# Queries and keys in strips of 32 partitions, and scores and maxima in turn, in two causal softmax layers

## The chip, the cores and the metric

The kernel runs on one core of one Trainium2 chip. It is one program of four transformer layers over the same activations, and the metric is the device time of one execution in microseconds: the median of the runs of a kernel. The engines are named as in the profile: PE is TensorE (the matrix products; PEld are its weight loads), DVE is VectorE, ACT is ScalarE, POOL is GpSimd and SP is SyncE.

## The reference, cut to what matters

Eight sequences of 512 tokens with 128 features go through four layers; each adds attention times a gated feed-forward part to its input. The change lies in layers 1 and 3, whose attention is causal softmax with 16 heads of 8 features. Layer 3 also adds a power-law decay to the scores.

```python
    x = L0_attn_x                                   # (8, 512, 128)
    ...
    def _L1_attn_ref(x, qkv_w, qkv_b, out_w, out_b):
        qkv = (x @ qkv_w + qkv_b).reshape(b, s, 3, h, hd)      # h = 16, hd = 8
        q, k, v = (qkv[:, :, 0], qkv[:, :, 1], qkv[:, :, 2])
        logits = jnp.einsum('bqhd,bkhd->bhqk', q, k)
        logits = jnp.where(causal_mask, -jnp.inf, logits) * scale
        att = jax.nn.softmax(logits, axis=-1)
        out = jnp.einsum('bhqk,bkhd->bqhd', att, v).reshape(b, s, d)
        return out @ out_w + out_b
    ...
    def _L3_attn_ref(x, Wq, bq, Wk, bk, Wv, bv, Wo, bo):
        scores = jnp.einsum('bhnd,bhmd->bhnm', Q, K) / jnp.sqrt(jnp.float32(dk))
        scores = scores + power_law_mask(N, DECAY_SCALE)[None, None]
        attn = jax.nn.softmax(scores, axis=-1)
        out = jnp.einsum('bhnm,bhmd->bhnd', attn, V)
        return out @ Wo + bo
    ...
    xn = _layernorm(x, axis=-1)
    s = _L1_attn_ref(xn, ...)
    g = _silu(_L1_ffn_ref(xn, ...))
    x = x + s * g
```

## The kernel before, in words

`softmax_layer` builds layers 1 and 3 alike. It writes one instruction list per engine by hand; semaphores order the engines against each other, and within an engine the written order is the order of work. A block is one sequence (B = 8), a group is four heads, and `body(b, ...)` goes through the 16 heads of a block. It is called with the block before, the current one and the next as parts, since work of three blocks meets in it; six of the eight blocks are one hardware loop.

For each head two sets of products of queries and keys are made. The first (`max_scores`, L1032, with its masks L1037) has queries as rows, for the maximum of each query over its keys: 512, 384, 256 and 256 columns for four blocks of 128 queries, in three parts. DVE reduces each part (`neg_maxima`, L826) to negated maxima. The second (`scores`, L1059, with causal masks L1074 in layer 1, or decay products L1066 and L1069 in layer 3) has keys as rows; ACT takes its exponentials (L563), and the products with the values (`times_values`, L1091) use those. The maxima run five heads ahead of the scores (AHEAD).

The three parts of the maxima, and everything else that passes through in between (new queries and keys, the transposed maxima, new tokens, new values, the attention output), share three PSUM banks in turn. `turns()` lists the order, and `turn()` makes PE wait until the bank's last user has been read. The scores have three banks of their own, and the products with the values two.

The hi and lo halves of queries and keys (a value rounded to the product's format, and the rest) stand in three copies of 32 partitions, four heads' 8 features in each; rows 96 to 111 of the keys are ones, and those of the queries hold the negated maxima. So a product over all rows would mix four heads. POOL therefore makes a masked copy of the queries for each head (`masked` L438, `masked_max` L447), and each product uses 96 or 112 to 128 rows. When a group's maxima are ready, PE transposes them (`transpose_max`, L1046) and ACT copies them beneath the queries (`max_to_sbuf`, L542).

The products with the values of a group are four visits (n = 0 to 3, one ahead of each of four heads' ends), each with four column strips of 32, one for each head.

## Time and profile before

| | us |
|---|---|
| median of 3 runs | 2647.44 (2641.88 to 2649.79) |
| profiled execution | 2649.08 |
| its span, from first to last instruction | 2647.3 |
| one block of layer 1, of layer 3 | 62.29, 75.84 |

The span's instructions are 47074. The profile gives for each engine the time in which it was busy, and for each instruction what the engine waited for before it. Layer 1's attention runs from about 700 to 1215 us of the span, layer 3's from about 1830 to 2450; layer 0 lies before, layer 2 in between, and the expert products of either softmax layer follow its attention. A row of a timeline merges instructions of one line that follow each other, as x4 says; its second number runs to the modelled end of the last one, so that it overlaps the next row, and the distance between the starts of two rows is what a row cost PE.

### The profile page before, as it was taken

The page shows a single profiled execution, that of the slowest core. Times are in us where ns is not written, and L with a number is a line of the kernel's source. Part 1 is how long each engine was busy: PE and PEld are TensorE (multiplying, and loading weights), DVE is VectorE, ACT ScalarE, POOL GpSimd, SP SyncE. Part 2 cuts the span into 40 slices and gives each one's busy share as a digit, 9 for nine tenths or more (in the row PEclk, how much of TensorE's full clock was granted, in tenths as well). Part 3 has the DMA queues.
Part 4 walks back from the last instruction along what each step waited for, and adds up shares of the span by engine and source line. Part 5 has one row for each costly group of instructions (what it writes and reads, how often), then busy time and mean ns, then how long its engine had stood idle before and what let it go on. Part 6 is the DMA issues. An engine that isn't in the chain of part 4 may idle for free. (4 is left out here: it accounts for less than half of the span.)

```text
span 2647.3 us, 47074 instructions
## 1 busy us (share of the span) xinstructions
PE 2162.0 (82%) x13742; PEld 1677.8 (63%) x13743; DVE 1613.9 (61%) x3399; ACT 1077.6 (41%) x2211; POOL 1005.6 (38%) x1101
## 2 busy tenths in 40 slices
PE   3888888877689988999964787856999999999994
PEld 2556555555566666667963565645777777777994
DVE  5777877777556565564456777776545555544444
ACT  2333333333155555555542323221444444444663
POOL 3222232332245544543543343432343434342444
PEclk9999899888599999999986887775999999999997
DMA  7100000001000000001230000010000000000223
GB/s 253 58 0 0 0 0 0 0 0 44 35 10 10 11 9 9 9 12 57 74 109 14 0 0 0 0 52 34 9 10 7 9 7 8 7 9 19 64 69 124
DMA packets 43013, 75.62 MB, mean 29 GB/s; under 512 B 8950, under 2 KB 32502, under 8 KB 41974
## 3 DMA queue, kind: packets, MB, share of 16 engines
q1 hardware_dynamic: 29500, 52.71, 6.0%
q0 software_dynamic: 9216, 19.94, 2.3%
q10 hardware_dynamic: 4224, 2.10, 0.3%
q8 instruction: 33, 0.54, 0.1%
q14 instruction: 40, 0.33, 0.0%
HBM read 52.70 MB, written 35.00 MB: 33 GB/s over the span
## 5 line engine op out<-in xcount | busy, mean ns | idle before, releaser
L826 DVE TENSOR_REDUCE neg_max<-psum 128x1 f32<-128x512 f32 (+3 forms) x1024 | 430.7, 483 | 394.6 <-PE psum L1037 394.3
L563 ACT ACTIVATE probs<-psum 128x384 f32<-128x384 f32 (+1 forms) x768 | 348.7, 527 | 279.1 <-PE psum L1069 171.4
L447 POOL TENSOR_SCALAR qm<-q,head_mask 16x512 fp32r<-16x512 f32 x256 | 175.6, 697 | 546.6 <-ACT q L542 297.0
L1032 PE MATMUL psum<-k,qm 96*128 96x256 f32 (+2 forms) x1024 | 238.0, 349 | 34.0 <-DVE neg_max L826 19.8
L494 POOL DMA_INDIRECT y_rows<-probs,to_row x160 | 154.8, 968 | 194.9 <-ACT probs L632 166.9
L1059 PE MATMUL psum<-qm,k 128*128 128x256 f32 (+2 forms) x1024 | 226.3, 343 | 0.3 <-ACT probs L563 0.3
L438 POOL TENSOR_SCALAR qm<-q,head_mask 96x512 fp32r<-96x512 f32 x256 | 178.5, 701 | 104.3 <-DVE q L795 90.4
L1032 PEld LDWEIGHTS psum<-k,qm 96*128 96x128 f32 x1024 | 176.5, 195 | 62.3 <-issue 20.2
L1059 PEld LDWEIGHTS psum<-qm,k 128*128 128x128 f32 x1024 | 176.3, 191 | 49.4 <-issue 24.2
L1091 PE MATMUL psum<-probs,vs 128*32 128x512 f32 (+3 forms) x2048 | 190.3, 445 | 0.0
L1524 ACT ACTIVATE silu<-psum 128x512 f32<-128x512 f32 x136 | 81.2, 597 | 228.3 <-PE psum L165 226.6
L1207 PE MATMUL psum<-wdn,probs 128*128 x1280 | 162.5, 275 | 0.0
L163 PE MATMUL psum<-xnT_hi,wup_hi 128*128 128x512 f32 x272 | 149.9, 551 | 12.4 <-DVE hid_raw L1650 12.4
L1066 PE MATMUL psum<-decay_hi,ident_r 128*128 128x256 f32 (+2 forms) x512 | 160.0, 323 | 0.0
L1717 PE MATMUL psum<-hid,wdn 128*128 128x512 f32 x272 | 147.4, 625 | 13.9 <-DVE hid L1659 13.9
L1069 PE MATMUL psum<-decay_lo,ident_r 128*128 128x256 f32 (+2 forms) x512 | 153.9, 323 | 0.0
L1207 PEld LDWEIGHTS psum<-wdn,probs 128*128 128x128 f32 x1280 | 152.8, 192 | 0.0
L1650 DVE TENSOR_TENSOR hid_raw<-psum,silu 128x512 f32<-128x512 f32 x128 | 88.4, 691 | 86.9 <-PE psum L165 86.7
L454 POOL DMA_INDIRECT sorted<-tok,place x128 | 129.2, 1009 | 30.0 <-issue 29.1
L1294 POOL TENSOR_SCALAR u_hi<-u 128x1152 fp32r<-128x1152 f32 x64 | 81.1, 1268 | 131.4 <-DVE u L1320 121.3
L1329 POOL TENSOR_TENSOR u_lo<-u,u_hi 128x1152 fp32r<-128x1152 f32 x48 | 126.6, 2637 | 3.3
L1384 PE MATMUL psum<-u_hi,upto 128*128 128x384 f32 x192 | 78.5, 409 | 46.7 <-POOL u_lo L1329 32.3
(266 smaller groups left out, 4968.1 us busy)
## 6 DMA issues: line engine op xcount, KB each, us to landing
xs<-sorted SPq DMA_DIRECT2D x84, 144.0 KB
probs<-y_rows SPq DMA_DIRECT2D x32, 256.0 KB, 4.1
wup<-l_wup SPq DMA_DIRECT2D x2, 2048.0 KB, 7.8
wdn<-l_wdn SPq DMA_DIRECT2D x2, 2048.0 KB, 7.7
y_rows<-probs,to_row POOLq DMA_INDIRECT x160, 2.2
stage<-l_wup SPq DMA_DIRECT2D x17, 128.0 KB, 2.2
x_res<-L_attn_x ACTq DMA_DIRECT2D x8, 256.0 KB, 6.4
sorted<-tok,place POOLq DMA_INDIRECT x128, 2.3
```

Source lines behind the costliest of these rows:

```text
L163: pe.matmul(out, w_hi, m["xnT_hi"][:, :], start=True, stop=False)
L438: pool.tensor_scalar(qm[0:96, h % QM, :], q4[0:96, gr, :].bitcast(F32), g["head_mask"][0:96, h:h + 1], 1.0, ALU.mult, ALU.mult).then_inc(s ...
L447: pool.tensor_scalar(qm[96:112, h % QM, :], q4[96:112, gr, :].bitcast(F32), g["head_mask"][96:112, h:h + 1], 1.0, ALU.mult, ALU.mult).then ...
L494: pool.indirect_dma_start(y_rows[:, :], bass.IndirectOffsetOnAxis(to_row[:, u, h:h + 1], 0), y_sb[:, u, h, :], None).then_inc(y_out[u].sem ...
L563: act.activation(probs[:, h % RH, at:at + n], bank[c][:, lo:lo + n], ACT.Exp, scale=float(HD) ** -0.5).then_inc(s["probs"].sem, 1)
L826: dve.tensor_reduce(neg_max[:, i, 96 + h:97 + h], src[:, lo:lo + n], AX.X, ALU.max, negate=True).then_inc(s["neg_max"].sem, 1)
L1032: pe.matmul(out[:, lo:lo + n], qm[0:96, h % QM, i * P:(i + 1) * P], k4[0:96, gr, 0:n], start=lo == 0, stop=False, skip_group_check=True)
L1059: pe.matmul(bank[c][:, lo:lo + n], k4[:, gr, kb * P:(kb + 1) * P], qm[:, h % QM, T - n:T], start=lo == 0, stop=False, skip_group_check=True)
L1066: pe.matmul(bank[c][:, lo:lo + n], g["ident_r"][:, :], g["decay_hi"][:, at:at + n], start=False, stop=False, skip_group_check=True)
L1069: last = pe.matmul(bank[c][:, lo:lo + n], g["ident_r"][:, :], g["decay_lo"][:, at:at + n], start=False, stop=True, skip_group_check=True)
L1091: last = pe.matmul(bank[6 + gr % 2][32 * j:32 * j + 32, q0:T], vs[:, gr % 2, kb, j, :], probs[:, (4 * gr + j) % RH, at:at + T - q0], start ...
L1207: last = pe.matmul(out, hid[u % 2][:, c, h * P:(h + 1) * P], wdn[:, bass.ds(e, 1), c * D:(c + 1) * D] .rearrange("p a c -> p (a c)"), star ...
```

## The change

Queries and keys are laid out anew: head j of a group has partitions 32j to 32j+31, with its 8 features three times (hi, lo and hi for one, hi, hi and lo for the other, by `bqk_low` and `is_low`) and in row 24 the negated maximum against a one. A product of one head then reads 24 or 32 rows and needs no mask over the heads: POOL's copies `masked` and `masked_max` and the tile `qm` go. ACT makes the part to subtract over all 128 partitions, and DVE the result over all 128. The transposed maxima are added to the queries by DVE straight from PSUM (`subtract_max`), where ACT copied them.

`scores` and `max_scores` become `scores_maxima`: a score product of head h and a maxima product of head h+5, which lie in neighbouring strips, are issued in turn, then all score masks (layer 3: decay products), then the maxima masks. `times_values` issues a group's four visits together, after heads 1, 5, 9 and 13. Other pieces move to other heads: the outputs' transposes to heads 3, 7, 11 and 15, the attention output from head 9 to 6. POOL's loop now holds only the scatters of tokens, eight for a block in a row, and `block_in`.

```diff
+            def subtract_max(k, gr, ahead):
+                dve.wait_ge(s["maxT"].sem, s["maxT"].now(k, gr + 1))
+                dve.tensor_tensor(q4[:, gr, :], q4[:, gr, :].bitcast(F32),
+                                  bank[turn_bank("maxT", ahead, gr, 0)][:, :], ALU.add)\
+                    .then_inc(s["max_t"].sem, 1)
...
             def queries_keys_lo(k, gr, ahead):
                 for a in range(2):
...
+                    dve.scalar_tensor_tensor(out=(k4 if a else q4)[:, gr, :],
+                                             in0=bank[turn_bank("qk", ahead, gr, a)][:, :],
+                                             scalar=bqk[:, a, gr:gr + 1],
+                                             in1=low_part[:, a, :].bitcast(F32), op0=ALU.add,
                                              op1=ALU.subtract).then_inc(s["qk_lo"].sem, 1)
...
+            def scores_maxima(b, h, parts):
+                prev, cur, nxt = parts
+                ahead, g2 = divmod(h + AHEAD, H)
+                k, gr, gr2 = b + ahead, h // 4, g2 // 4
+                nxt_max = cur if ahead == 0 else nxt
+                rows = slice(32 * (h % 4), 32 * (h % 4) + 32)
+                rows2 = slice(32 * (g2 % 4), 32 * (g2 % 4) + KQ)
...
+                for (c, kb, lo, n), (part, i, lo2, n2) in zip(blocks, pieces):
+                    if cur:
+                        if kb != 2:
+                            pe.wait_ge(s["probs"].sem, s["probs"].now(b, 3 * (h - 1) + c + 1))
+                        pe.matmul(bank[c][:, lo:lo + n], k4[rows, gr, kb * P:(kb + 1) * P],
+                                  q4[rows, gr, T - n:T], start=lo == 0, stop=False,
+                                  skip_group_check=True)
+                    if nxt_max:
+                        if part not in outs:
+                            outs[part] = turn(b, parts, "max", ahead, g2, part)
+                        n2 = max(n2, 256)
+                        pe.matmul(outs[part][:, lo2:lo2 + n2], q4[rows2, gr2, i * P:(i + 1) * P],
+                                  k4[rows2, gr2, 0:n2], start=lo2 == 0, stop=False,
+                                  skip_group_check=True)
+                for c, kb, lo, n in blocks if cur else ():
...
+                for part, i, lo2, n2 in pieces if nxt_max else ():
+                    last = pe.matmul(outs[part][:, lo2 + i * P:lo2 + (i + 1) * P],
+                                     g["ident_bf"][:, :], g["causal_q"][:, :], start=False,
+                                     stop=True, skip_group_check=True)
+                    if i != 1:
+                        last.then_inc(s["max_ps"].sem, 1)
...
             def body(b, *parts):
                 prev, cur, nxt = parts
                 for h in range(H):
-                    if cur:
-                        scores(b, h)
-                    if cur if hh < H else nxt:
-                        max_scores(b + hh // H, hh % H, hh // H, parts)
-                    if h < 4 and prev:
-                        times_values(b - 1, 3, h)
-                    if h >= 4 and cur:
-                        times_values(b, h // 4 - 1, h % 4)
...
+                    scores_maxima(b, h, parts)
+                    if h == 1 and prev:
+                        times_values(b - 1, 3)
+                    if h in (5, 9, 13) and cur:
+                        times_values(b, h // 4 - 1)
```

PE in a block of layer 1, before: one head's scores with their masks, the maxima of the head five ahead with theirs, one visit to the values.

```order
L1059 MATMUL psum<-qm,k_1 128x512
L1059 MATMUL psum<-qm,k_1 128x384
L1059 MATMUL psum<-qm,k_1 128x256 x2
L1074 MATMUL psum<-causal_k,ident_bf 128x128 x4
L1032 MATMUL psum<-k_1,qm 128x512
L1032 MATMUL psum<-k_1,qm 128x384
L1032 MATMUL psum<-k_1,qm 128x256 x2
L1037 MATMUL psum<-causal_q,ident_bf 128x128 x4
L1091 MATMUL psum<-probs,vs 32x384 x4
```

PE after the change, the same place: L1009 are score products (L1031 their masks), L1016 maxima products (L1037 theirs).

```order
L1009 MATMUL psum<-q_1,k_1 128x512
L1016 MATMUL psum<-k_1,q_1 128x512
L1009 MATMUL psum<-q_1,k_1 128x384
L1016 MATMUL psum<-k_1,q_1 128x384
L1009 MATMUL psum<-q_1,k_1 128x256
L1016 MATMUL psum<-k_1,q_1 128x256
L1009 MATMUL psum<-q_1,k_1 128x256
L1016 MATMUL psum<-k_1,q_1 128x256
L1031 MATMUL psum<-causal_k,ident_bf 128x128 x4
L1037 MATMUL psum<-causal_q,ident_bf 128x128 x4
```

The maxima products stood behind the head's scores and score masks; now each stands between two score products, and the score masks stand behind all of them. PE after the change, between two heads, at the end of head 9 of a block: the four visits to the values (L1053).

```order
L1037 MATMUL psum<-causal_q,ident_bf 128x128 x4
L1053 MATMUL psum<-probs,vs 32x512 x4
L1053 MATMUL psum<-probs,vs 32x384 x4
L1053 MATMUL psum<-probs,vs 32x128 x4
L1053 MATMUL psum<-probs,vs 32x256 x4
L1009 MATMUL psum<-q_1,k_1 128x512
```

A visit stood behind each head; now four stand behind one head, and the heads between them have none. DVE after the change, around a group's transposed maxima: L781 are the reductions, L752 is the subtraction, L789 and L793 normalise an output.

```order
L781 TENSOR_REDUCE neg_max<-psum 128x1 x8
L752 TENSOR_TENSOR q_1<-q_1,psum 128x512
L781 TENSOR_REDUCE neg_max<-psum 128x1 x4
L789 RECIPROCAL den<-psum 128x16
L793 TENSOR_TENSOR o_tok<-psum,den 128x4x32
L781 TENSOR_REDUCE neg_max<-psum 128x1 x4
```

L752 is new on DVE; before, reductions followed each other here and ACT did the copy.

## Rows read from the trace of the kernel before

**Rows 1.** The page, busy time, share of the span and instructions of each engine

```profile
PE 2162.0 (82%) x13742; PEld 1677.8 (63%) x13743; DVE 1613.9 (61%) x3399; ACT 1077.6 (41%) x2211; POOL 1005.6 (38%) x1101
```

**Rows 2.** Busy time by stretch, one block of layer 1 and of layer 3

```profile
core 0: us, PE busy (x) PEld busy (x) DVE busy (x) ACT busy (x) POOL busy (x), PEclk, DMA share, GB/s
1009.41:1071.70 62.29, 55.94 (x464) 40.42 (x464) 37.75 (x87) 33.05 (x67) 30.61 (x41) 1.00 0.03 9
2106.70:2182.54 75.84, 70.79 (x529) 55.86 (x529) 38.28 (x87) 33.16 (x67) 30.78 (x41) 1.00 0.02 8
```

**Rows 3.** Groups by line and shape, layer 1: busy us, mean ns | idle before

```profile
L826 DVE TENSOR_REDUCE neg_max<-psum 128x1 f32<-128x512 f32 x120 | 82.9, 691 | 138.0 <-PE psum L1037 137.7
```

**Rows 4.** Timeline, one group of layer 1: start us, us, instruction [idle before <-releaser]

```profile
1007.67 1.68 DVE L826 TENSOR_REDUCE neg_max<-psum 128x1 f32<-128x512 f32 x4 [0.24 <-PE psum L1037]
...
1009.41 0.65 PE L1046 MATMUL psum<-ident,neg_max 128*112 128x128 f32 x4 [1.25 <-DVE neg_max L826]
...
1009.82 0.88 PE L1059 MATMUL psum<-qm,k 128*128 128x512 f32 x4
1010.10 0.59 ACT L542 ACTIVATE q<-psum 16x512 fp32r<-16x512 f32 x1 [2.00 <-PE psum L1046]
...
1010.55 0.40 PE L1074 MATMUL psum<-causal_k,ident_bf 128*128 128x128 bf16 x4
...
1010.75 0.89 PE L1032 MATMUL psum<-k,qm 96*128 96x512 f32 x4
...
1011.48 0.40 PE L1037 MATMUL psum<-causal_q,ident_bf 128*128 128x128 bf16 x4
1011.75 1.68 DVE L826 TENSOR_REDUCE neg_max<-psum 128x1 f32<-128x512 f32 x4 [2.39 <-PE psum L1037]
...
1011.81 0.64 PE L1091 MATMUL psum<-probs,vs 128*32 128x256 f32 x8
...
1012.38 0.92 PE L1059 MATMUL psum<-qm,k 128*128 128x512 f32 x4
...
1014.40 1.07 PE L1091 MATMUL psum<-probs,vs 128*32 128x512 f32 x8
...
1015.40 0.50 PE L1001 MATMUL psum<-xnT_hi,wqk_hi 128*128 128x512 f32 x1
...
1018.70 0.50 PE L1032 MATMUL psum<-k,qm 96*128 96x256 f32 x2 [0.32 <-DVE k L795]
...
1020.65 1.06 PE L1016 MATMUL psum<-wv,xnT 128*128 128x128 f32 x8
...
1021.83 0.69 DVE L804 TENSOR_TENSOR v_f<-psum,bv 128x512 f32<-128x512 f32 x1 [0.35 <-PE psum L1016]
```

**Rows 5.** Timeline, decay products of one head of layer 3

```profile
2102.74 0.40 PE L1066 MATMUL psum<-decay_hi,ident_r 128*128 128x512 f32 x1
...
2103.80 0.28 PE L1066 MATMUL psum<-decay_hi,ident_r 128*128 128x256 f32 x1
...
2103.92 0.28 PE L1069 MATMUL psum<-decay_lo,ident_r 128*128 128x256 f32 x1
...
2104.03 0.81 PE L1032 MATMUL psum<-k,qm 96*128 96x512 f32 x4
```

**Rows 6.** Timeline, start of layer 1, a step without products with values

```profile
721.68 0.65 PE L1037 MATMUL psum<-causal_q,ident_bf 128*128 128x128 bf16 x4
...
723.79 0.30 PEld L1032 LDWEIGHTS psum<-k,qm 96*128 96x128 f32 x2 [0.34 <-DVE neg_max L826]
...
724.13 0.40 PE L1037 MATMUL psum<-causal_q,ident_bf 128*128 128x128 bf16 x4
```

**Rows 7.** Timeline of PE near 1104 us, layer 1

```profile
1102.12 0.50 PE L1032 MATMUL psum<-k,qm 96*128 96x256 f32 x2 [0.34 <-DVE k L795]
...
1104.47 1.08 PE L1046 MATMUL psum<-ident,neg_max 128*112 128x128 f32 x4 [1.25 <-DVE neg_max L826]
...
1108.13 0.40 PE L1037 MATMUL psum<-causal_q,ident_bf 128*128 128x128 bf16 x4
```

More of the change, by code:

```diff
@@ L459, in _ @@
             block_in(0)
-            for h in range(MASK_AHEAD):
-                masked(0, h)
-            pool.wait_ge(s["qm"].sem, s["qm"].now(0, MASK_AHEAD))
-            for h in range(4):
-                masked_max(0, h)
-            pool.wait_ge(s["qm_max"].sem, s["qm_max"].now(0, 4))
             pool.wait_ge(route, PLACED)
@@ L468, in _ @@
             for b in range(B):
[L469 to L486 removed]
+                if b < B - 1:
+                    block_in(b + 1)
+                for i in range(NB):
+                    scatter(b * NB + i)
+                pool.wait_ge(scattered, 16 * 2 * NB * (b + 1))
             with pool.Fori(0, TILES // RING) as it:
@@ L857, in body @@
                         neg_maxima(b + hh // H, hh % H, hh // H)
+                    if h % 4 == 2 and (cur if h < 14 else nxt):
+                        gr = h // 4 + 1
+                        subtract_max(b + gr // 4, gr % 4, gr // 4)
                     if h % 4 == 0 and cur:
@@ L1045, in transpose_max @@
                 for i in range(NB):
-                    last = pe.transpose(out[0:112, i * P:(i + 1) * P], neg_max[:, i, :],
+                    last = pe.transpose(out[:, i * P:(i + 1) * P], neg_max[:, i, :],
                                         g["ident"][:, :])
                 last.then_inc(s["maxT"].sem, 1)
-            def scores(b, h):
-                gr = h // 4
-                pe.wait_ge(s["qm_max"].sem, s["qm_max"].now(b, h + 1))
-                blocks = [(0, 0, 0, T), (1, 1, 0, T - P), (2, 3, 0, 256), (2, 2, 256, 256)]
-                for c, kb, lo, n in blocks:
-                    if kb != 2:
-                        pe.wait_ge(s["probs"].sem, s["probs"].now(b, 3 * (h - 1) + c + 1))
-                    pe.matmul(bank[c][:, lo:lo + n], k4[:, gr, kb * P:(kb + 1) * P],
-                              qm[:, h % QM, T - n:T], start=lo == 0, stop=False,
-                              skip_group_check=True)
-                for c, kb, lo, n in blocks:
+            def scores_maxima(b, h, parts):
[5 more added lines that the diff above has]
+                rows2 = slice(32 * (g2 % 4), 32 * (g2 % 4) + KQ)
+                if cur and h % 4 == 0:
+                    pe.wait_ge(s["max_t"].sem, s["max_t"].now(b, gr + 1))
+                if nxt_max and g2 % 4 == 0:
+                    pe.wait_ge(s["qk_lo"].sem, s["qk_lo"].now(k, 2 * gr2 + 2))
+                blocks = [(0, 0, 0, T), (1, 1, 0, T - P), (2, 3, 0, 256), (2, 2, 256, 256)]
+                pieces = [(part, *x) for part, xs in enumerate(MAX_PARTS) for x in xs]
+                outs = {}
+                for (c, kb, lo, n), (part, i, lo2, n2) in zip(blocks, pieces):
[13 more added lines that the diff above has]
+                for c, kb, lo, n in blocks if cur else ():
@@ L2232, in lay_out, with biases @@
     r = {"L0_attn_x": a["L0_attn_x"].reshape(B * T, D)}
+    p_row = np.arange(P)
     def four(w):
-        return np.tile(w.reshape(D, 4, 1, 32), (1, 1, 4, 1)).reshape(D, 4, P)
+        x = np.zeros((D, 4, 4, 4, HD), np.float32)
+        x[:, :, :, :3, :] = w.reshape(D, 4, 4, 1, HD)
+        return x.reshape(D, 4, P)
+    copy = p_row // HD % 4
+    low = np.stack([copy == 1, copy == 2], 1).astype(np.float32)
+    def biases(q, k):
+        x = np.stack([four(np.broadcast_to(v, (D, D)))[0].T for v in (q, k)], 1)
+        x[KQ::32, 1, :] = 1.0
+        parts = x.reshape(4, 4, HD, 2, 4)
+        lows = np.zeros_like(parts)
+        lows[:, 1, :, 0, :], lows[:, 2, :, 1, :] = parts[:, 1, :, 0, :], parts[:, 2, :, 1, :]
+        return {"bqk": c(x), "bqk_low": c(lows.reshape(P, 2, 4)), "is_low": c(low)}
     def rows(v):
@@ L2251, in lay_out @@
     r["l1_wqk"] = c(np.stack([four(qkv[:, :D]), four(qkv[:, D:2 * D])], 1).reshape(D, -1))
-    r["l1_bqk"] = c(np.stack([four(np.broadcast_to(v, (D, D)))[0].T
-                              for v in (bias[:D], bias[D:2 * D])], 1))
+    r.update({f"l1_{n}": v for n, v in biases(bias[:D], bias[D:2 * D]).items()})
     r["l1_wv"] = c(qkv[:, 2 * D:])
```

174 lines of the change are left out of this document (52 added, 122 removed).

## The prediction, made before the changed kernel had run

> **What bounds the kernel now.** The page comes first: TensorE (PE) is busy for 82% of the span, VectorE (DVE) for 61% [rows 1]. That mean hides the stages, so next comes the view of busy time by stretch, over exactly one block (16 heads) of either softmax layer. PE is busy for 55.94 of 62.29 us in layer 1 and for 70.79 of 75.84 us in layer 3, at full granted clock; DVE for 61% and 50% [rows 2]. Read that far, PE is the bound and its products are what a change has to shorten. The timeline of one group of heads says where PE still stands: 1.25 us ahead of the transposed maxima and 0.32 us behind the making of new queries and keys, both for DVE [rows 4].
>
> Those waits are the visible end of a chain that runs through every head. I call the time from one head's maxima masks (L1037) to the next head's masks a step. DVE starts 0.27 us after the first mask product (1011.48, 1011.75) and needs 1.68 us for the head's four reductions; PE goes on 0.06 us behind the last of them (1007.67 plus 1.68 is 1009.35, PE at 1009.41) [rows 4]. The first reduction, of 512 columns, takes 0.69 us [rows 3]. So of the three banks that the maxima use, the first is free 0.27+0.69+0.06 = 1.02 us after the masks began and the last 0.27+1.68+0.06 = 2.01 us after. The kernel before pays little for this, because between two heads' maxima PE has a whole head of scores (0.73 us of products, 0.20 us of masks) and a quarter of the products with the values to do. How little room is left shows in the one kind of step without such a quarter, at the start of layer 1: 721.68 to 724.13, 2.45 us, and even there PE waited 0.34 us for the reductions [rows 6].
>
> **The change part by part.** POOL's masked copies go. None of the waits of rows 4 to 7 was ended by POOL, so this gives nothing. The scatters that POOL now issues together are waited for only by the attention output one block later: nothing. The queries and keys are rounded over 128 partitions instead of 96 and 32 with the same 512 columns; the nearest row for 128 partitions is the 0.69 us of L804 [rows 4], no longer than what it replaces: nothing, and at most a few hundredths.
>
> Values at once. A visit of 256 columns takes 0.57 us (1011.81 to 1012.38) and one of 512 columns 1.00 us (1014.40 to 1015.40) [rows 4], so 256 columns cost 0.43 us and a visit 0.14 us besides. The four masks ahead of a visit last 0.33 us (1011.48 to 1011.81), but 0.20 us ahead of full-height products (1010.55 to 1010.75): 0.13 us to enter. Three visits in four disappear, 3 x 0.27 = 0.8 us a group; what stays is 1280 columns, 2.15+0.14 = 2.29 us, now in one piece.
>
> Strips. Scores and maxima of one head each are 1408 columns, 0.73 us [rows 4]; at best the two run beside each other in 0.64 us. The trace of before has no product on 32 rows, so the two ends are: beside each other, as the four column strips of the values do, or one after the other as now. I take the former. Changing between strips and full height costs a seam each way; the nearest rows are the 0.13 us on entering column strips and the 0.14 us of a visit [rows 4]. I take 0.13, between 0 and twice that.
>
> But what hid the chain is now in front of it. The second score product stands in PE's order behind the first maxima product, and that one waits for its bank; the score masks (layer 3: the decay products) come only after the last maxima product, which waits for the last bank. From that bank on, PE owes two products of 256 columns (0.12 us each: 2103.80, 2103.92 [rows 5]), a seam of 0.13 and the score masks of 0.20: 0.56 us. Step by step, for a block of layer 1:
> - heads 0, 3, 7, 11, nothing added: 2.01+0.56 = 2.57, four times 10.3.
> - heads 5, 9, values: 0.33+2.29, then no bank is waited for: seam 0.13, pairs 0.64, seam 0.13, masks 0.20: 3.7, twice 7.4.
> - heads 2, 10, 14, transposed maxima: PE has nothing left to do until 2.01. The next engine starts 0.69 us after the transposes do (1009.41, 1010.10 [rows 4]); it was ACT with 0.59 us and is DVE with 0.69. The bank of the transposes is the next head's last: 2.01+0.69+0.69+0.06+0.56 = 4.0, three times 12.0.
> - head 6, the same with the attention output's addition (0.69) behind it on DVE, and one product of 384 columns (0.17) after that: 4.9.
> - heads 8, 12, 15, queries and keys: they can start at 1.02, and from their start to the bank that DVE gives back are 3.30 us (1015.40 to 1018.70 [rows 4]), of which before hid 1.5 under the scores: 1.02+3.30+0.56 = 4.9, three times 14.6.
> - head 1, values, then queries and keys: 2.62+3.30+0.56 = 6.5.
> - head 13, values, then the new value rows, whose addition starts 1.18 us after their products and takes 0.69 (1020.65, 1021.83 [rows 4]): 2.62+1.18+0.69+0.06+0.56 = 5.1.
> - head 4, the new tokens, with two ACT copies of 0.6 as in L542: 3.4.
>
> That is 64.2 us against 62.3, +1.9. In layer 3 the decays, 1.29 us (2102.74 to 2104.03 [rows 5]), stand in the place of the 0.20: 64.2 + 16 x 1.09 = 81.7 against 75.8, +5.9, since there before had hidden almost the whole chain under them. With 7.5 full blocks a layer (the first and the last lack a part): 7.5 x 7.8 = +59 us. So the products get shorter and the waits take more than that.
>
> The Trainium skill's page "TensorEngine Tiling (Array Packing)" (section "PSUM Bottleneck") speaks against this change too: tiling speeds up TensorE, not the emptying of PSUM, which may become the bottleneck. The 2.45 us step agrees.
>
> **The clock.** In the blocks shown PE is granted 1.00, the 2.4 GHz level [rows 2]. At two places of sixteen blocks (near 916 and 1104 us) products run at the 1.2 GHz level: the transposes take 1.08 instead of 0.65 us, and from them to the next masks are 3.66 us (1104.47 to 1108.13) instead of 2.07, 1.59 lost. PE had idled 0.34 and 1.25 us in the 2.7 us ahead of that [rows 7]. After the change PE idles more than that in the steps with transposes, in those with queries and keys, and nearly so in the empty ones, some 12 a block. The lower end is nothing, the upper 8 falls a block at 1.3 us (part of the loss fills waits), 156 us. I take two a block, nearest to what the row shows for a like place: 2 x 1.3 x 15 = +40 us.
>
> The sum: +59 +40 = +99 us. The profiled execution took 2649.08 us around a span of 2647.3; the median of the runs is 2647.44, so the same step leads to 2746 us.
>
> **Rivals.**
> - *One after the other.* The strips don't run beside each other. The value steps lose 0.64 us each (four a block), the others 0.1: 3.5 x 15 = 52 us more, 2798 us. For it: no row of before shows row strips. Against: the column strips do run together. On this the skill's "TensorE: Matmul & The Clock Gate" (Part 3, "The mechanism") says that weight loads overlap with a running product only where the row group differs; by that each strip would also wait for its own loads, and the time would lie between 2746 and 2798. No run here shows it.
> - *The clock falls at nearly every such place*: 2647+59+156 = 2862 us. For it: the rows at 1104; against: most such places of before pass without a fall.
> - *PE stays the bound* (faster). Products decide, as 90% and 93% busy say: 0.68 us a head and 3.2 us of visits a block, 14 us x 15 = 212, 2435 us if all of it comes, about 2540 if half does. It decides if the reductions are out of the way by the time a head's second product is due, that is if a step without added work takes under 2.1 us. Against: 2.45 us with a wait in it, on fewer dependences.
> - *It cancels.* Seams cost nothing (2.5 us a block, 37 us less), the pairs hide a little more, no clock is lost: 2647 us, give or take 8.
>
> **How the numbers follow.** Forecast 0.45, one after the other 0.22, clock 0.10, PE stays the bound 0.15, cancelled 0.08. Differences under 0.3% (8 us) can't be told from no change here: faster 0.15, within 0.08, slower 0.77. The range leaves out most of the fast rival and the far part of the clock's: 2640 to 2850 us. The forecast's own range, from free seams without clock loss to twice the seams with it, is 2669 to 2783.
>
> **What would show it.** Right: PE less busy in a block (near 65 to 70% of it), with its idle time ahead of the maxima products and ahead of the transposes put down to DVE's reductions, about 1 us a head in all and 1.7 us at each transpose; empty steps of about 2.6 us in layer 1 and 3.7 in layer 3; blocks of 64 and 82 us plus the clock's part; values of 2.3 us in one piece; a granted clock under 0.97 in layer 1. Wrong: blocks under 62 and 75 us, or empty steps near 2 us, which would mean that the chain is shorter than its rows; score and maxima products of a pair that start a full product apart would show the second rival.

## The result, and the profile after

The changed kernel takes 2883.97 us (median of 4 runs, 2865.69 to 2887.89) against 2648.61 us of the kernel before beside it: 1.088 times as long, 95% interval 1.083 to 1.093. The forecast was 2746 us in 2640 to 2850. The sign was right; of +235 us it had +99. Medians here and below are of fast executions; one of the six of e24 below, 3228.78 us at a granted clock of 0.62, is left out.

Two lines of the page of the changed kernel: busy time and instructions of each engine, as [rows 1], and the granted clock in 40 equal slices of the span, in tenths; last the same line of the kernel before.

```profile
PE 2321.8 (81%) x13742; PEld 1708.8 (59%) x13743; DVE 1630.8 (57%) x3463; ACT 1056.0 (37%) x2147; POOL 636.5 (22%) x585
...
PEclk9999999985677787768986878858998988988997
...
PEclk9999899888599999999986887775999999999997
```

PE has the same 13,742 products, busy 160 us longer. POOL lost 369 us of work, and that gave nothing (e10 below, which lacks it too, takes as long as the kernel before). The new thing is the clock: where layer 1 begins (slice 10 here, 11 before) both have 5 tenths, but behind that the kernel before has 9 in layer 1 and the changed one 6 to 8 (slices 11 to 18).

Busy time of each engine in one block of 16 heads of layer 1 and of layer 3, changed kernel, columns as in [rows 2]:

```profile
1116.40:1191.50 75.10, 64.57 (x464) 41.92 (x464) 39.88 (x91) 31.37 (x63) 16.02 (x17) 0.80 0.08 24
2252.10:2342.00 89.90, 78.59 (x528) 55.94 (x528) 39.74 (x91) 32.09 (x63) 8.41 (x9) 0.91 0.02 7
```

The blocks grew from 62.29 to 75.10 and from 75.84 to 89.90 us, and the granted clock in them fell from 1.00 to 0.80 and 0.91. Where the clock is up, the steps are nearly as forecast. The timeline of PE and DVE in the changed kernel, head 5 of a block of layer 1 (start us, us, instruction, idle before):

```profile
1126.39 0.39 PE L1037 MATMUL psum<-causal_q,ident_bf 128*128 128x128 bf16 x4
...
1126.65 1.68 DVE L781 TENSOR_REDUCE neg_max<-psum 128x1 f32<-128x512 f32 x4 [0.25 <-PE psum L1037]
1126.71 2.36 PE L1053 MATMUL psum<-probs,vs 128*32 128x512 f32 x32
...
1129.00 0.49 PE L1009 MATMUL psum<-q,k 32*128 32x512 f32 x1
1129.01 0.49 PE L1016 MATMUL psum<-k,q 24*128 24x512 f32 x1
...
1129.34 0.33 PE L1009 MATMUL psum<-q,k 32*128 32x384 f32 x1
1129.34 0.33 PE L1016 MATMUL psum<-k,q 24*128 24x384 f32 x1
...
1129.84 0.40 PE L1031 MATMUL psum<-causal_k,ident_bf 128*128 128x128 bf16 x4
...
1130.08 0.39 PE L1037 MATMUL psum<-causal_q,ident_bf 128*128 128x128 bf16 x4
...
1131.08 1.16 PE L1081 MATMUL psum<-wo,o_T 128*128 128x128 f32 x8 [0.62 <-DVE neg_max L781]
```

The values take 1129.00 less 1126.71, 2.29 us, the forecast's number; the two products of a pair start 0 to 10 ns apart, so strips do run beside each other; the pairs and one seam take 0.84 us (forecast 0.77); from mask to mask (1126.39, 1130.08) are 3.69 us (forecast 3.7). Some 7 us earlier in the same block, a group's transposed maxima (L982), then from head 3's masks to head 4's, with the transposes of an output (L1063) in the wait for DVE:

```profile
1116.43 0.66 PE L982 MATMUL psum<-ident,neg_max 128*128 128x128 f32 x4 [1.61 <-DVE neg_max L781]
...
1118.99 0.63 PE L1037 MATMUL psum<-causal_q,ident_bf 128*128 128x128 bf16 x4
1119.34 1.69 DVE L781 TENSOR_REDUCE neg_max<-psum 128x1 f32<-128x512 f32 x4 [1.53 <-PE psum L1037]
1119.42 1.06 PE L1063 MATMUL psum<-ident,u_sb 128*128 128x128 f32 x4
1120.41 0.79 PE L1009 MATMUL psum<-q,k 32*128 32x512 f32 x1
1120.41 0.79 PE L1016 MATMUL psum<-k,q 24*128 24x512 f32 x1
...
1121.00 0.52 PE L1009 MATMUL psum<-q,k 32*128 32x384 f32 x1
...
1121.88 0.61 PE L1031 MATMUL psum<-causal_k,ident_bf 128*128 128x128 bf16 x4
...
1122.29 0.63 PE L1037 MATMUL psum<-causal_q,ident_bf 128*128 128x128 bf16 x4
```

In head 3's step the 512-column products last 0.79 instead of 0.49 us and the next pair comes 0.59 us later (1120.41, 1121.00) instead of 0.34: the 1.2 GHz level. It begins behind the 1.61 us for which PE waited ahead of the transposes, a place that the forecast named, but it lasts through the whole step, although PE waits nowhere from 1116.43 to 1122.29. The step takes 1122.29 less 1118.99, 3.30 us, instead of the 2.66 of its like (heads 7 and 11) at the full level. So what the forecast lacked is mostly the clock, and the question for the experiments is what lowers it and what keeps it low.

### The profile page after: what moved, and what is told of

Read it like the earlier page. It is cut to its first block and busy times, and to the rows that moved or that the text cites. A ratio compares the mean times of both kernels' runs of the same rounds, so it can differ in the third digit from the quotient of the medians.

```text
span 2882.0 us, 45580 instructions
## 1 busy us (share of the span) xinstructions
PE 2321.8 (81%) x13742; PEld 1708.8 (59%) x13743; DVE 1630.8 (57%) x3463; ACT 1056.0 (37%) x2147; POOL 636.5 (22%) x585
## 5 line engine op out<-in xcount | busy, mean ns | idle before, releaser
L781 DVE TENSOR_REDUCE neg_max<-psum 128x1 f32<-128x512 f32 (+3 forms) x1024 | 431.3, 484 | 478.8 <-PE psum L1037 478.8
L1016 PE MATMUL psum<-k,q 24*128 24x256 f32 (+2 forms) x1024 | 349.4, 429 | 86.2 <-DVE k L743 24.3
L1009 PE MATMUL psum<-q,k 32*128 32x256 f32 (+2 forms) x1024 | 348.4, 426 | 1.8 <-ACT probs L516 1.6
L1016 PEld LDWEIGHTS psum<-k,q 24*128 24x128 f32 x1024 | 191.3, 215 | 171.5 <-DVE neg_max L781 46.7
L1009 PEld LDWEIGHTS psum<-q,k 32*128 32x128 f32 x1024 | 199.5, 214 | 84.5 <-issue 63.1
L430 POOL TENSOR_SCALAR xn_b<-tok 128x512 f32<-128x512 f32 x16 | 12.2, 764 | 875.3 <-PE psum L968 804.7
L1023 PE MATMUL psum<-decay_hi,ident_r 128*128 128x256 f32 (+2 forms) x512 | 194.0, 387 | 0.0
L1053 PE MATMUL psum<-probs,vs 128*32 128x512 f32 (+3 forms) x2048 | 190.6, 523 | 0.0
L1026 PE MATMUL psum<-decay_lo,ident_r 128*128 128x256 f32 (+2 forms) x512 | 177.6, 363 | 0.0
L494 ACT ACTIVATE low_part<-psum,bqk_low,is_low 128x512 fp32r<-128x512 f32 x128 | 95.9, 777 | 198.8 <-PE psum L961 198.7
L1287 POOL TENSOR_TENSOR u_lo<-u,u_hi 128x1152 fp32r<-128x1152 f32 x48 | 127.1, 2647 | 3.3
L1037 PE MATMUL psum<-causal_q,ident_bf 128*128 128x128 bf16 x1024 | 124.5, 257 | 0.0
L1023 PEld LDWEIGHTS psum<-decay_hi,ident_r 128*128 128x128 f32 x512 | 109.7, 214 | 24.8 <-issue 2.5
```

Of the source, the lines that this page charges most:

```text
L781: dve.tensor_reduce(neg_max[:, i, 32 * (h % 4) + KQ:32 * (h % 4) + KQ + 1], src[:, lo:lo + n], AX.X, ALU.max, negate=True).then_inc(s["neg ...
L1009: pe.matmul(bank[c][:, lo:lo + n], k4[rows, gr, kb * P:(kb + 1) * P], q4[rows, gr, T - n:T], start=lo == 0, stop=False, skip_group_check=True)
L1016: pe.matmul(outs[part][:, lo2:lo2 + n2], q4[rows2, gr2, i * P:(i + 1) * P], k4[rows2, gr2, 0:n2], start=lo2 == 0, stop=False, skip_group_c ...
L1023: pe.matmul(bank[c][:, lo:lo + n], g["ident_r"][:, :], g["decay_hi"][:, at:at + n], start=False, stop=False, skip_group_check=True)
L1026: last = pe.matmul(bank[c][:, lo:lo + n], g["ident_r"][:, :], g["decay_lo"][:, at:at + n], start=False, stop=True, skip_group_check=True)
L1037: last = pe.matmul(outs[part][:, lo2 + i * P:lo2 + (i + 1) * P], g["ident_bf"][:, :], g["causal_q"][:, :], start=False, stop=True, skip_gr ...
```

## The experiments

Theory A, the prediction's: PE's waits for DVE let the clock fall. Theory B: the products on 32 and 24 of the array's 128 rows let it fall, however busy PE is. Theory C: something else that came with the strips. "Ratio" is against the kernel before, run beside it, with its 95% interval.

### The change taken apart

**e1_sequence_at_once**: strips and values at once, but a head's scores with their masks first, then the maxima, as before.

```diff
-                for (c, kb, lo, n), (part, i, lo2, n2) in zip(blocks, pieces):   # score, maxima, score, ...
+                for c, kb, lo, n in blocks if cur else ():                       # scores, then their masks,
...
+                for part, i, lo2, n2 in pieces if nxt_max else ():               # then the maxima
```

> The changed kernel with its strips and its values at once, but the products in the order of the kernel before: the four score products and their masks, then the four maxima products and their masks. Theory A (maxima products between the score products put their bank waits, which DVE ends, ahead of the next scores; PE idles in every step, and its clock falls to 1.2 GHz): the score products again cover DVE, a block of layer 1 takes 62 to 66 us at a granted clock of 0.95 or more, 2640 to 2760 us in all. Theory B (products on 32 rows, or the values in one piece, lower the clock by themselves): clock 0.8 to 0.9 as in the changed kernel, 2800 us or more.

**e3_strips_only**: e1 and, beside it, the values in four visits, with the outputs and the attention output at the heads of before; of the change the strips are left and the layout that they need. The line that matters:

```diff
-                    if h in (5, 9, 13) and cur:
-                        times_values(b, h // 4 - 1)
+                    if h >= 4 and cur:
+                        times_values(b, h // 4 - 1, h % 4)
```

> Strips alone: 32-row products, but in sequence as before, and the values in four visits as before; ACT's and POOL's masking work stays gone. Theory A: PE is bound as before, 2600 to 2680 us at a granted clock of 0.98 in the softmax layers. Theory B (32-row products lower the clock by themselves): 2760 us or more, clock under 0.93 there.

**e2_turns_spread**: the same edit of the values, with the products in turn.

> The changed kernel with strips and products in turn, but the values in four visits, one a head, where the kernel before has them. Theory A: a visit of some 0.57 us falls into the wait for the banks, so that four bare steps and one long one become five like ones; the idle time of PE goes down, blocks of layer 1 of 62 to 68 us, 2650 to 2780 us. If the values at once are not part of the loss: 2850 to 2900 us as the changed kernel. Theory B (the 32-row products): 2800 us or more, with a low clock although PE waits less.

**e9_mask_each_pair**: the changed kernel, each maxima mask behind its pair.

```diff
-                for part, i, lo2, n2 in pieces if nxt_max else ():               # behind the score masks
+                    if nxt_max:                                                  # in the loop over the pairs
                         last = pe.matmul(outs[part][:, lo2 + i * P:lo2 + (i + 1) * P],
                                          g["ident_bf"][:, :], g["causal_q"][:, :], ...
```

> The changed kernel with one thing moved: each maxima mask is issued right behind its pair of products, so that DVE can start its first reduction some 0.7 us (layer 1) or 1.7 us (layer 3) earlier and the banks come free one by one. Theory A: the chain through DVE gets shorter than PE's own work, PE idles less and keeps its clock: blocks of layer 1 of 56 to 64 us, 2480 to 2680 us. Theory B: the 32-row products are still there, so the clock stays at 0.8 to 0.9 and the time at 2780 us or more.

Measured: e1 3122.86 us (ratio 1.178, 1.174 to 1.182), e3 3192.04 (1.206, 1.201 to 1.211), e2 2818.91 (1.065, 1.060 to 1.070), e9 2891.52 (1.090, 1.085 to 1.096). Theory A, waits alone, falls with e3: it has the order of before, waits no more than before, and is the slowest of all. The strips alone cost 21%. Issuing the products in turn takes 239 us off (3123 to 2884), or 373 with the values spread (3192 to 2819); spreading the values takes 65 us off in turn (2884 to 2819) and costs 69 in sequence (3123 to 3192). Stretches of 300 us of layer 1, e3 first, then e9, columns as in [rows 2]:

```profile
900.00:1200.00 300.00, 284.75 (x1503) 178.46 (x1503) 129.78 (x295) 102.19 (x206) 25.06 (x27) 0.68 0.02 6
```

```profile
900.00:1200.00 300.00, 290.10 (x1634) 161.19 (x1634) 145.61 (x319) 110.65 (x223) 41.09 (x44) 0.69 0.04 12
```

PE is busy for 95% and 97%, more than the 90% of [rows 2], at a clock of 0.68 and 0.69. e9 did what it was meant to (PE waits less, busy 86% of the span instead of 81%) and gained nothing in all. From its first score mask to its last, layer 1 takes 662 us against the changed kernel's 600, at a clock of 0.69 against 0.78 (900 to 1200 us); from the first decay product to the last, layer 3 takes 665 against 708, at 0.98 against 0.89 (2100 to 2400 us). What layer 3 gained, the clock took back in layer 1. The timeline of PE in e3:

```profile
1003.11 0.77 PE L982 MATMUL psum<-ident,neg_max 128*128 128x128 f32 x4 [1.26 <-DVE neg_max L781]
1003.81 1.54 PE L1005 MATMUL psum<-q,k 32*128 32x512 f32 x4
1005.28 0.61 PE L1020 MATMUL psum<-causal_k,ident_bf 128*128 128x128 bf16 x4
1005.82 1.54 PE L1031 MATMUL psum<-k,q 24*128 24x512 f32 x4
1007.29 0.61 PE L1035 MATMUL psum<-causal_q,ident_bf 128*128 128x128 bf16 x4
1007.83 1.08 PE L1050 MATMUL psum<-probs,vs 128*32 128x256 f32 x8
...
1022.26 1.54 PE L1005 MATMUL psum<-q,k 32*128 32x512 f32 x4
```

This fall begins behind a wait of 1.26 us; the kernel before has the same wait (1.25 us in [rows 4]) and goes on at the full level. Then PE has no idle time for nearly 20 us, and every set of 1408 columns takes 1.47 us from start to start (1003.81, 1005.28; 0.73 in [rows 4]): the 1.2 GHz level all along, though PE never waits. In e1 the level also falls with no wait ahead of it:

```profile
1083.61 0.39 PE L960 MATMUL psum<-xnT_hi,wqk_lo 128*128 128x512 f32 x1
...
1084.17 0.90 PE L1005 MATMUL psum<-q,k 32*128 32x512 f32 x4
...
1085.33 1.06 PE L1031 MATMUL psum<-k,q 24*128 24x512 f32 x4
...
1086.65 1.31 PE L1005 MATMUL psum<-q,k 32*128 32x512 f32 x4
...
1088.43 1.54 PE L1031 MATMUL psum<-k,q 24*128 24x512 f32 x4
```

From 1077.23 to 1092 us PE is never idle here. The level rises at about 1083.4 us, during six full-row products that make new queries and keys (L959 to L961, from 1081.82 on), and is down again at 1087 us, after one head's scores and maxima and part of the next head's scores.

The Trainium skill's page "TensorE: Matmul & The Clock Gate" (Part 1, "What's actually happening") says that the gate follows how busy TensorE has recently been. Taken as the busy share of a profile, this case disagrees: 95% busy had 0.68 (e3) and 90% busy had 1.00 ([rows 2]).

### Only the rows

**e10_strips_128_rows** and **e11_strips_64_rows** change the partitions of both operands in e3 and nothing else but the scale of the exponentials (1e-4):

```diff
-                rows = slice(32 * (h % 4), 32 * (h % 4) + 32)
-                rows2 = slice(32 * (g2 % 4), 32 * (g2 % 4) + KQ)
+                rows = slice(0, P)         # e11: the half of 64 rows that holds the head's strip
+                rows2 = slice(0, P)
```

> The kernel of e3_strips_only with one thing changed: its score and maxima products take all 128 rows instead of the 32 or 24 of one head, so each sums four heads (the exponentials' scale is made small, so that they stay finite); columns, order, waits and every other engine's work are those of e3. Theory B (products that feed few of the array's rows let the clock fall, however busy PE is): the clock comes back to 0.97 or more in the softmax layers, and the time to 2600 to 2700 us. Rival C (the new projections, ACT's low_part or POOL's missing work make e3 slow, not the rows): 3150 us or more as e3.

> As e10_strips_128_rows, but 64 rows, so each product sums two heads. Theory B says that it lies between e3 (3192 us) and e10, with a clock between theirs; 2750 to 3000 us if the clock follows the rows gradually, 2600 to 2700 us if 64 rows are as good as 128. Rival C: 3150 us or more.

**e18_before_32_rows** is the mirror of e10, the kernel before with fewer rows (the operands of the two products, shortened; the scale as in e10):

```diff
-        qm[0:96, h % QM, i * P:(i + 1) * P], k4[0:96, gr, 0:n]
+        qm[0:32, h % QM, i * P:(i + 1) * P], k4[0:32, gr, 0:n]
...
-        k4[:, gr, kb * P:(kb + 1) * P], qm[:, h % QM, T - n:T]
+        k4[0:32, gr, kb * P:(kb + 1) * P], qm[0:32, h % QM, T - n:T]
```

> The kernel before, with nothing moved: only its score and maxima products are cut to rows 0 to 31 of their 128 and 96 (the parts of the sum on the other rows are left out; the exponentials' scale is small). Theory B (rows): the clock falls to 0.65 to 0.75 in the softmax layers and the time goes to 3100 to 3250 us, as e3. Rival C (something else of the strips kernels): 2640 to 2660 us, no change.

Measured: e10 2645.57 us (0.999, 0.998 to 1.000), e11 3029.84 (1.145, 1.140 to 1.149), e18 3137.00 (1.188, 1.181 to 1.195). Stretches of layer 1 of e10, e11 and e18:

```profile
900.00:1150.00 250.00, 226.02 (x1840) 162.34 (x1840) 157.00 (x361) 121.88 (x251) 32.74 (x35) 0.99 0.04 12
```

```profile
900.00:1200.00 300.00, 284.73 (x1504) 178.28 (x1502) 130.18 (x297) 103.03 (x206) 28.72 (x32) 0.68 0.02 6
```

```profile
900.00:1200.00 300.00, 282.44 (x1637) 175.91 (x1630) 132.18 (x309) 117.33 (x238) 106.43 (x143) 0.76 0.02 7
```

The same columns in the same order take 546 us longer on 32 and 24 rows than on 128, and the kernel before loses 489 us when only its rows are cut. Theory C falls with both. So does the scale as a cause, since e10 has it and keeps 0.99. Nor is it the change from strip to strip: e18 uses rows 0 to 31 for every head. Mean length of the 512-column products, e3 and then e10, groups by line and shape at 900 to 1100 us (busy us, mean ns, idle before):

```profile
L1005 PE MATMUL psum<-q,k 32*128 32x512 f32 x35 | 22.4, 640 | 0.0
```

```profile
L1005 PE MATMUL psum<-q,k 128*128 128x512 f32 x50 | 23.6, 472 | 0.0
```

It isn't the data: of the 96 rows that the kernel before multiplies for the maxima, 72 are masked to zero, and it keeps its clock with 24 rows of data, where e3 with as many loses it. It is the rows that the instruction addresses. The expectation for e11 missed: 64 rows in sequence help nothing in layer 1 (0.68, as e3) and only part of the way in layer 3 (0.88 from 2100 to 2400 us, e3 0.66, e10 1.00), so the time is 30 us above the range.

### How much is left for the waits

**e12_turns_64_rows**: the changed kernel, with a pair that fills the array. **e22_turns_128_rows**: the same with full rows, so that a pair runs one after the other.

```diff
-                rows = slice(32 * (h % 4), 32 * (h % 4) + 32)
-                rows2 = slice(32 * (g2 % 4), 32 * (g2 % 4) + KQ)
+                rows = slice(0, 64)        # e22: slice(0, P)
+                rows2 = slice(64, P)       # e22: slice(0, P)
```

> The changed kernel, with its turns and its values at once, but the score products take rows 0 to 63 and the maxima products rows 64 to 127, so that a pair side by side fills the array (each sums two heads, not those of the reference; the exponentials' scale is small). Theory B: clock 0.97 or more in the softmax layers, blocks at the sums of the full-clock steps, 66 to 68 us in layer 1 and 83 to 86 us in layer 3, 2740 to 2800 us in all. Theory A (PE's waits for DVE let the clock fall, whatever the rows): 2850 to 2900 us as the changed kernel.

> The changed kernel, its turns and its values at once, but each product on all 128 rows (sums of four heads, the exponentials' scale small), so that the two of a pair cannot run beside each other. It has the prediction's chain through DVE and its waits, with the rows of before. Theory A (waits lower the clock): a clock under 0.95 in the softmax layers. Theory B: 0.97 or more there; the step is the chain of the prediction with products one after the other, 2700 to 2820 us (the prediction's rival had 2798 us).

Measured: e12 2794.17 us (1.054, 1.052 to 1.056), e22 2753.97 (1.039, 1.037 to 1.041). Stretches of layers 1 and 3 of e12, and one block of each layer of e22:

```profile
900.00:1200.00 300.00, 251.37 (x1978) 165.75 (x1975) 169.91 (x388) 133.04 (x269) 32.86 (x35) 0.87 0.03 10
2100.00:2400.00 300.00, 259.64 (x1846) 183.39 (x1845) 138.03 (x317) 109.52 (x220) 41.27 (x44) 0.97 0.04 12
```

```profile
1049.00:1116.50 67.50, 56.85 (x464) 40.65 (x464) 39.73 (x91) 31.18 (x63) 16.07 (x17) 1.00 0.08 26
2132.00:2216.50 84.50, 73.87 (x528) 56.14 (x528) 39.72 (x91) 31.17 (x63) 8.40 (x9) 1.00 0.02 7
```

With full rows the prediction's chain is there without the clock: e22 waits as the chain says and its blocks keep 1.00. That it ends 8 us from the forecast is luck. The forecast has 40 us for the clock, which e22 does not lose, and pairs side by side, where those of e22 run one after the other; with the rival's 52 us for that and none for the clock the prediction's terms give 2647 + 59 + 52 = 2758 us.

The expectation for e12 came in time and missed in the clock: 0.97 was expected in layer 1 and 0.87 came. Falls remain at the kind of place that the forecast meant, for instance the transposes behind three waits of one group:

```profile
1006.85 0.44 PE L1016 MATMUL psum<-k,q 64*128 64x384 f32 x1 [0.52 <-DVE q L743]
...
1007.51 0.38 PE L1016 MATMUL psum<-k,q 64*128 64x256 f32 x1 [0.20 <-DVE k L743]
...
1010.17 1.12 PE L982 MATMUL psum<-ident,neg_max 128*128 128x128 f32 x4 [1.61 <-DVE neg_max L781]
```

But e22, which differs from e12 in the rows alone (and so in whether a pair runs side by side), has nearly the same waits. The costliest kind, from 900 to 1200 us (waited for: us in total, times, longest), reads alike in both; then e22's transposes behind such a wait, and its stretch:

```profile
PE psum L982 <- DVE neg_max L781: 20.9, 13, 1.6
```

```profile
1067.62 0.66 PE L982 MATMUL psum<-ident,neg_max 128*128 128x128 f32 x4 [1.61 <-DVE neg_max L781]
```

```profile
900.00:1200.00 300.00, 253.92 (x2038) 182.06 (x2037) 173.90 (x397) 136.47 (x274) 32.87 (x35) 0.98 0.03 10
```

PE is busy for 84 and 85% of the two stretches, and the clock is 0.87 on 64 rows and 0.98 on 128. So the waits alone cost next to nothing: a wait sets off a fall here where the products around it address few rows.

### Work added, and orders that fill the array

**e19_turns_filler**: e2 with two full-row products ahead of each head's scores.

```diff
+                        for _ in range(2 if c == 0 else 0):
+                            pe.matmul(bank[c][:, 0:T], k4[:, gr, 0:P], q4[:, gr, :],
+                                      start=True, stop=False, skip_group_check=True)
                         pe.matmul(bank[c][:, lo:lo + n], k4[rows, gr, kb * P:(kb + 1) * P],
```

> The kernel of e2_turns_spread, whose computation it keeps, with two products of 512 columns on all 128 rows ahead of each head's first score product, which overwrites them: 0.43 us a head at the full clock, laid where PE waits for the banks of the maxima. Theory B: full-row work raises the clock from 0.77 in layer 1 to 0.85 or more; 2700 to 2800 us, less than the 2819 us of e2 although PE does more. If only the work counts: 2819 us and up to 16 x 16 x 0.43 = 110 us more.

Measured: 2760.08 us (1.042, 1.039 to 1.045), as expected: 512 more products make e2 59 us faster. Layer 1 of e2, then of e19:

```profile
900.00:1200.00 300.00, 266.16 (x1890) 159.87 (x1886) 162.70 (x373) 128.65 (x259) 33.74 (x37) 0.78 0.03 10
```

```profile
900.00:1200.00 300.00, 271.23 (x2264) 167.79 (x2264) 182.53 (x417) 142.82 (x288) 32.76 (x35) 0.99 0.03 10
```

**e15_masks_spread_64_rows**, **e16_max_masks_first_64_rows** and **e17_mask_second_pair_64_rows** take e12's rows and e2's visits, and move the maxima masks: behind each pair, ahead of the score masks, or the first behind the second pair and the rest behind the fourth (the order as a sketch, not code):

```diff
-                # pairs 0 to 3, score masks, maxima masks 0 to 3
+                # e15: pair 0, maxima mask 0, pair 1, maxima mask 1, ..., score masks
+                # e16: pairs 0 to 3, maxima masks 0 to 3, score masks
+                # e17: pairs 0 and 1, maxima mask 0, pairs 2 and 3, maxima masks 1 to 3, score masks
```

> As e12_turns_64_rows (rows 0 to 63 and 64 to 127, sums of two heads), with each maxima mask right behind its pair as in e9 and the values in four visits as in e2. Theory B: PE bound by its own work at a granted clock near 0.97; blocks of layer 1 of 54 to 60 us and of layer 3 of 68 to 75 us, 2500 to 2620 us. Theory A: a clock under 0.9 in the places where PE waits, 2700 us or more.

> The changed kernel with rows 0 to 63 for the scores and 64 to 127 for the maxima (sums of two heads, the exponentials' scale small), the values in four visits, and the maxima masks ahead of the score masks and decays. Theory B (rows): the clock is 0.9 or more in the softmax layers, and the chain through DVE starts 0.2 us earlier in layer 1 and 1.2 us earlier in layer 3: blocks of 58 to 63 us and 70 to 76 us, 2560 to 2680 us. If the chain through DVE is not what binds at that clock, the earlier masks bring nothing: 2700 us or more.

> As e16, but the first maxima mask already behind the second pair of products, the three others behind the fourth: one mask stands between pairs where e15 had three. Theory: DVE starts another 0.3 us earlier than in e16 at the price of one more seam on PE; blocks of 57 to 64 us and 69 to 76 us, 2550 to 2690 us; above 2720 us if each mask between pairs costs PE as much as in e15.

Measured: e15 2749.06 us (1.038, 1.035 to 1.042), e16 2632.22 (0.995, 0.993 to 0.997), e17 2618.92 (0.988, 0.985 to 0.991). The last two came as expected. The expectation for e15 missed: PE is busy for 98% there at a clock of 0.98, because each mask between pairs costs PE its seams. In e15 a pair of 512 columns with its mask is 0.60 us apart from the next, where pairs alone are 0.34 (1129.00, 1129.34 in the changed kernel):

```profile
1001.65 0.50 PE L1009 MATMUL psum<-q,k 64*128 64x512 f32 x1
...
1002.25 0.44 PE L1009 MATMUL psum<-q,k 64*128 64x384 f32 x1
```

The 117 and 130 us between e15 and e16 or e17 are the price of those seams. e16 and e17 were granted 0.98 and 0.97 in layer 1 (900 to 1200 us), on the 64 rows that had 0.87 in e12: with the values spread and the masks ahead PE waits less (busy 88 and 92%, 84% in e12). Neither edit was tried by itself on 64 rows; on 32 rows with two fillers the order of the masks alone is worth 64 us (e19 2760 us, e21 below 2697).

**e20_masked_64_rows** computes the reference in e17's order: POOL's masked copies are back, heads are placed so that h and h+5 lie in different halves (two places of a longer edit, shortened).

```diff
-                rows = slice(32 * (h % 4), 32 * (h % 4) + 32)
+                rows = slice(64 * (h % 2), 64 * (h % 2) + 64)
...
-                                  q4[rows, gr, T - n:T], ...
+                                  qm[rows, h % QM, T - n:T], ...   # strips at (0, 2, 1, 3), the others zero
```

> The reference's computation in the order of e17_mask_second_pair_64_rows: POOL copies each head's queries with the other strips masked to zero, as before, strips are placed so that heads h and h+5 lie in different halves, and products take 64 rows, 0 to 63 for even heads and 64 to 127 for odd ones, so a pair fills the array. If the rows alone decide and POOL's masks are hidden, 2600 to 2640 us, as e17 (2619 us) and faster than both kernels; if PE comes to wait for POOL's masks, 2660 us or more.

**e21_mask_second_pair_filler**, **e23_one_filler** and **e24_one_filler_layer_1** compute it on 32 rows in e17's order with e19's fillers: two, one, one in layer 1 alone.

```diff
-                        for _ in range(2 if c == 0 else 0):                      # e21
+                        for _ in range(1 if c == 0 else 0):                      # e23
+                        for _ in range(1 if c == 0 and not power_law else 0):    # e24
```

> The order of e17_mask_second_pair_64_rows on the changed kernel's own rows (32 and 24), with the two full-row products of e19_turns_filler ahead of each head's scores; the reference's computation. Theory B: the fillers hold the clock up only where PE has room for them; e19 minus the earlier start of DVE: 2650 to 2740 us. 2760 us or more if the order of the masks is worth nothing at that clock.

> The kernel of e21_mask_second_pair_filler with one full-row product of 512 columns ahead of each head's scores in place of two; it computes the reference. In e21 the granted clock was 1.00 in both layers and PE busy for 96% and 99.8% of the stretches, so the fillers themselves bind there. If one still holds the clock, 256 x 0.22 = 56 us come off at most: 2640 to 2680 us. If the clock falls below 0.9 in layer 1: 2700 us or more.

> As e23_one_filler, but without a filler in layer 3, where the decays are full-row products and e2 was granted 0.94 without any. 2610 to 2670 us if the clock holds there with DVE starting earlier; 2680 us or more if PE's own work in layer 3, no longer waiting, lets it fall.

Measured: e20 2640.43 us (0.997, 0.996 to 0.998), e21 2696.52 (1.017, 1.015 to 1.019), e23 2681.30 (1.014, 1.011 to 1.016), e24 2666.03 (1.007, 1.005 to 1.010). e20 is faster than the changed kernel and level with the one before (0.3% less, at the upper edge of its expectation); e23 lies just above its range. One block of each layer of e20 and a group of its page:

```profile
1026.60:1089.40 62.80, 55.90 (x465) 32.80 (x465) 41.07 (x91) 31.22 (x64) 30.97 (x41) 1.00 0.03 9
2142.90:2218.20 75.30, 72.96 (x533) 48.23 (x528) 40.31 (x91) 31.29 (x64) 30.55 (x41) 1.00 0.02 8
```

```profile
L1050 PE MATMUL psum<-qm,k 64*128 64x256 f32 (+2 forms) x1024 | 310.3, 381 | 15.5 <-POOL qm L439 14.0
```

The clock holds, but in layer 1 PE still waits (89% busy), and POOL's masks ended 14 us of waits; e17, without them, is 22 us faster, but sums two heads. Fillers win part of the clock's loss back and pay for it in PE time. No kernel here that computes the reference is clearly faster than the one before.

## Why the prediction was wrong in size

- **The step that failed is the clock's: "I take two a block, nearest to what the row shows for a like place".** At 1.3 us a fall that is 2.6 us a block. Measured against the steps at the full level (next point), the block of layer 1 loses 75.10 less 65.8, 9.3 us, and that of layer 3 89.90 less 84.6, 5.3 us; over the whole kernel the clock takes 235 less 92, 143 us, where 40 were forecast. The forecast had PE's waits as the only cause, and [rows 7] show such a fall truly, over by the next head's masks. But no row of before has a product on few rows, and the part on strips bounded only their duration (side by side or not), never their effect on the clock. Few rows let the same wait lower the clock (e12 against e22), keep it low while PE works on without a wait (e3) and lower it without one (e1). Of the 143 us, 90 go with 64 rows in place of 32 and 24 (changed kernel to e12, 2884 to 2794 us). The 53 left in e12 are near the 40 forecast, but that is no confirmation: with 128 rows and the same waits they are gone, as e22's blocks, +5.2 and +8.7 us at a clock of 1.00, make up its +105 us by themselves. What in the rows the clock goes by stays open.
- **The chain was right in kind and a third too short**: +92 against +59. At the full level the steps of e12 add up to 65.8 us in layer 1 and 84.6 in layer 3, 7.5 x (3.5 + 8.8) = +92 us over [rows 2]. Measured and forecast steps: bare 2.66 and 2.57; values 3.68 and 3.7; transposed maxima 4.1 and 4.0; head 6 4.89 and 4.9; new queries and keys 5.0 to 5.1 and 4.9; head 1 6.7 and 6.5; head 13 5.2 and 5.1; head 4 3.65 and 3.4. In layer 3 the decays add 1.18 a step, not 1.09. The errors are small, but nearly all have one sign.
- **One row was misread.** The 2.45 us step of [rows 6] begins with masks that last 0.65 instead of 0.40 us, at the 1.2 GHz level (granted 0.50 from 720 to 721.6 us); it is no clean measure of the chain. It stood as evidence that the chain binds, against the fast rival, not in the sum.
- **The rivals.** "One after the other" is refuted by the pairs' starts, 0 to 10 ns apart. "The clock falls at nearly every such place", 2862 us at 0.10, was nearest in time, and that is luck: its condition is the waits, and e22 has them without the falls. "PE stays the bound" and "it cancels" did not come.
- **The marks named**: values 2.3 us and empty steps 2.6 came; idle time ahead of the maxima products and transposes, put down to DVE, came (1.61 us ahead of a transpose, forecast 1.7); PE at 65 to 70% of a block did not (86%). The slow level is not the reason, since e22's block at 1.00 has 84%: PE is idle for 10.5 us of a block, about half of what that mark meant. Steps that were taken as empty hold the transposes of an output (1.06 us at 1119.42); whether that is the whole difference is not shown. The granted clock under 0.97 was named, and came at 0.80.

The sum as measured: chain 92, clock 143, together 235 us; forecast 59 and 40.

## What to carry to other kernels

Small contractions placed in strips run beside each other, but products on 32 or 64 of the array's rows can cost the clock of everything around them (64 rows side by side kept it in e16 and e17, not in e12); ask of each stage how much of its time TensorE works with full rows, not how busy it is. A busy share beside a granted clock under 1.00 is no sign of a bound engine: read the clock of the stretch first. To test it, change only the operands' partitions, or add full-row work and see whether the time falls.

## What the hardware showed unexpectedly

- The same columns on 32, 64 and 128 rows, in sequence: 3192, 3030 and 2646 us; granted clock in layer 1 0.68, 0.68 and 0.99.
- Rows masked to zero kept the clock as full ones do: the kernel before on 96 and 128 rows, mostly zeros, has 1.00 [rows 2].
- Products on 32 and 24 rows lowered the clock with no idle time ahead (e1, 1087 us), and the same waits lowered it to 0.87 on 64 rows and not on 128 (0.98; e12, e22).
- Adding 512 products that are thrown away made a kernel 59 us faster (e19 against e2, clock 0.78 to 0.99 in layer 1).
- A strip product and its neighbour start 0 to 10 ns apart; a mask on all rows behind a pair of 512 columns puts the next pair off by about 0.25 us (e15).
